# Row sums of two query chunks on GpSimd instead of one, in a two-layer attention kernel, with the tail of layer 0 reordered

### Which function is being tuned?

```python
# x: (4, 256, 64, 64); n = 4096 positions; everything in float32
def layer0(x):                                  # q, k, v: 64 channels
    energy = einsum('bcn,bcm->bnm', q, k)
    att = softmax over all n*n entries of an image
    out = conv1x1(einsum('bcm,bmn->bcn', v, att), Wo, bo)
    return gamma * out + x
def layer1(x):                                  # q, k: 32 channels, v: 256
    energy = einsum('bdi,bdj->bij', q, k)
    attention = softmax(energy, axis=-1)
    return gamma * einsum('bcj,bij->bci', v, attention) + x
```

### What does the change do?

GpSimd sums the `prob` tiles of chunks 0 and 1, into two accumulators, and each sum waits for VectorE's `low1` of the same block. ScalarE's `sum_pair` of the 16 pairs of chunk 1 is gone, so these pairs wait for VectorE's reduction alone. The two pairs that stood ahead of step 0 move into steps 5 and 10, which take two pairs each. `turn_rows` writes to an energy bank and no longer to bank 6, and step 14's pair no longer waits for it. VectorE adds the two halves of an accumulator before TensorE sums it over the keys (4 small matmuls for each of two chunks in place of 16 for one). The scaling and adding of the outputs of chunks 0 and 1 goes to steps 35, 37, 40 and 42. GpSimd's memset of the ones rows moves into layer 0's last blocks, its low part of a value tile to step 4, and a cast to four columns on VectorE becomes a reduction. Layer 0's last projections and ScalarE's moves of them are placed at other blocks.

```diff
-WO_AT = {BLOCKS - 18: 0, BLOCKS - 13: 3, BLOCKS - 11: 4, BLOCKS - 9: 5, BLOCKS - 7: 6, BLOCKS - 5: 1, BLOCKS - 3: 2}
+ONES_AT = BLOCKS - AHEAD + 2
+WO_AT = {BLOCKS - 18: 0, BLOCKS - 13: 3, BLOCKS - 12: 4, BLOCKS - 8: 5, BLOCKS - 6: 6, BLOCKS - 4: 1, BLOCKS - 2: 2}
-WO_MOVE_AT = {BLOCKS - 6: 3, BLOCKS - 4: 4, BLOCKS - 2: 5, BLOCKS - 1: 6}
+WO_MOVE_AT = {BLOCKS - 10: 3, BLOCKS - 8: 4, BLOCKS - 6: 5, BLOCKS - 4: 6}
...
-FIRST_SUM_AT = PAIRS + 1
-FIRST_OUT_AT = PAIRS + 6
-Z_ORDER = [1, 0, 2, 3]
+DOUBLE = (5, 10)
+def pairs_of(step):
+    if step >= ROWS_AT:
+        return [g for g in [step + LEAD] if g < QC * GROUP]
+    first = GROUP + step + len([d for d in DOUBLE if d < step])
+    return [first, first + 1] if step in DOUBLE else [first]
+SUMMED = 2
+SUM_AT = 1
+SCALED_AT = {2 * PAIRS + 3: (0, 0), 2 * PAIRS + 5: (0, 1), 2 * PAIRS + 8: (1, 0), 2 * PAIRS + 10: (1, 1)}
+Z_ORDER = [0, 2, 1, 3]
...
@@ TensorE
-                    if n == NC - 1 and t == 1:
-                        pe.wait_ge(p1_vhi, NC - 1)
-                        if not values_on_pool(NC - 2):
-                            pe.wait_ge(*values_done(NC - 2))
-                        pair(GROUP, 6)
...
-            def step_pair(step):
-                g = step + LEAD
-                if g < QC * GROUP:
-                    pe.wait_ge(pair_free, g - GROUP)
...
+            def step_pair(g):
+                if g == GROUP:
+                    pe.wait_ge(p1_vhi, NC)
+                elif g <= SUMMED * GROUP:
+                    pe.wait_ge(pair_max, g - GROUP)
+                else:
+                    pe.wait_ge(pair_free, g - SUMMED * GROUP)
+                pair(g, 6)
+            def sum_over_keys(n, bank):
+                pe.wait_ge(sum_halves, n + 1)
+                for q in range(TPC):
+                    last = mm(ps[:, bank, q:q + 1], zacc(n)[:, q * P:(q + 1) * P], ones[:], start=True, stop=True)
+                last.then_inc(sum_keys, 1)
...
-                            pe.wait_ge(pair_free, (n + 1) * GROUP)
-                            turn_rows(n + 1, 6)
+                            pe.wait_ge(s1_prob, step + 1)
+                            turn_rows(n + 1, spare)
...
-                    if u == ROWS_AT and not final and step + LEAD < QC * GROUP:
-                        pe.wait_ge(rows_in, n + 2)
-                        step_pair(step)
+                    if len(pairs) == 2:
+                        step_pair(pairs[1])
             turn_rows(0, 4)
-            pe.wait_ge(pair_free, 1)
-            pair(GROUP + 1, 6)
@@ ScalarE
-            sum_pair(GROUP, 6)
...
-                if SLOTS <= step < PAIRS + SLOTS:
+                if SLOTS <= step < SUMMED * PAIRS + SLOTS:
                     act.wait_ge(s1_sum, step - SLOTS + 1)
...
-            sum_pair(GROUP + 1, 6)
-                    if step + LEAD < QC * GROUP:
-                        sum_pair(step + LEAD, 6)
+                    for g in pairs_of(step):
+                        if g >= SUMMED * GROUP:
+                            sum_pair(g, 6)
@@ GpSimd
+                if i == ONES_AT:
...
+                    nc.gpsimd.memset(ks[K1:K1R, :].bitcast(F32), 1.0).then_inc(ones_set, 1)
...
-            nc.gpsimd.memset(ks[K1:K1R, :].bitcast(F32), 1.0).then_inc(ones_set, 1)
-            pool.wait_ge(ones_set, 1)
-            low_values1(NC - 2)
-            for u in range(PAIRS):
-                pool.wait_ge(s1_prob, u + 1)
+            for step in range(SUMMED * PAIRS):
+                n, u = divmod(step, PAIRS)
+                if step == SLOTS:
+                    low_values1(NC - 2)
+                pool.wait_ge(s1_lo, step + 1)
...
@@ VectorE
-                nc.vector.tensor_copy(neg_rows[:, :, 0], row_neg[:]).then_inc(rows_hi, 1)
+                nc.vector.tensor_reduce(neg_rows[:, :, 0], units, AX.X, ALU.min).then_inc(rows_hi, 1)
...
-                        if u == ROWS_AT:
-                            low1(u + 1, n)
-                        reduce_pair(step + LEAD, 6)
+                    if pairs:
+                        reduce_pair(pairs[0], 6)
...
-                    if step == FIRST_OUT_AT:
...
-                        add_out(0)
+                    if step in SCALED_AT:
+                        scale_late(*SCALED_AT[step])
...
-            reduce_pair(GROUP, 6)
             low1(0, 0)
-            reduce_pair(GROUP + 1, 6)
```

More of the change, by code:

```diff
@@ L163, with summed_at @@
 ROWS_AT = 14
-FIRST_SUM_AT = PAIRS + 1
-FIRST_OUT_AT = PAIRS + 6
-Z_ORDER = [1, 0, 2, 3]
+DOUBLE = (5, 10)
[8 more added lines that the diff above has]
+Z_ORDER = [0, 2, 1, 3]
 def z_count(n):
     return Z_ORDER.index(n) + 1
+def summed_at(step, after):
+    n, u = divmod(step, PAIRS)
+    return n - 1 if u == after and 1 <= n <= SUMMED else None
 BQK0, BQK1, BO0, BV1, G0, G1, BV0, BQK0S, NPC = 0, 1, 2, 4, 6, 7, 8, 9, 10
@@ L203, in build, with zacc, raw @@
         att = sb("att", [P, N], F32)
-        zacc = att[:, 0:WIDE]
+        def zacc(n):
+            return att[:, n * 3 * WIDE:(n * 3 + 1) * WIDE]
         zrow = att[:, 2 * WIDE:3 * WIDE].rearrange("p (s n) -> p s n", s=2)
-        raw = att[:, WIDE:2 * WIDE].rearrange("p (h n) -> p h n", h=CT)
+        def raw(n):
+            return att[:, (1 - n % 2) * WIDE:(2 - n % 2) * WIDE].rearrange("p (h n) -> p h n", h=CT)
         xhi = phi[:, :, :].rearrange("p s (k n) -> p s k n", k=CT)
@@ L253, in build @@
         rz = sb("rz", [P, TPC], F32)
-        rzg = sb("rzg", [P, 2, TPC], F32)
+        rzg = sb("rzg", [P, QC, TPC], F32)
         z_dram = nc.dram_tensor("z_dram", (QC, P, TPC), F32, kind="Internal").ap()
@@ L376, in build @@
         s1_first = sem("s1_first")
-        first_sum = sem("first_sum")
-        first_scaled = sem("first_scaled")
+        sum_halves = sem("sum_halves")
+        sum_keys = sem("sum_keys")
+        late_scaled = sem("late_scaled")
         s1_av = sem("s1_av")
@@ L438, in z_over @@
                 sp.wait_ge(z_scale, z_count(n))
-                sp.dma_start(z_dram[n], rzg[:, n % 2, :]).then_inc(z_out, 16)
-                sp.wait_ge(z_out, 16 * z_count(n))
+                sp.dma_start(z_dram[n], rzg[:, n, :]).then_inc(z_out, 16)
+                sp.wait_ge(z_out, 16 * (n + 1))
                 if n >= 2:
@@ L445, in z_over, with store @@
                              z_dram[n].rearrange("q t -> (q t)").partition_broadcast(P)).then_inc(z_in, 16)
[L447 to L451, removed]
+            def store(n):
                 for k in range(CT):
@@ L455, in _ @@
                     sp.dma_start(out[:, n, k, :], xs[:, n, k, :]).then_inc(out_stored, 16)
+            z_over(0)
+            z_over(1)
+            store(0)
+            z_over(2)
+            store(1)
+            z_over(3)
+            store(2)
+            store(3)
             sp.wait_ge(out_stored, 16 * QC * CT)
@@ L741, in chunk1 @@
                     step = n * PAIRS + u
+                    pairs = pairs_of(step)
+                    spare = 2 * (u % 2)
                     if u + 1 < PAIRS or not final:
@@ L748, in chunk1 @@
                             pe.wait_ge(s1_prob, step)
+                        if summed_at(step, SUM_AT + 1) is not None:
+                            pe.wait_ge(z_recip, z_count(n - 1))
                         if u + 1 == PAIRS:
@@ L767, in chunk1 @@
                                     last = attend1(u, n, part, lo, j, k)
-                                if k == 0 and lo == 0 and part is phi:
-                                    step_pair(step)
+                                if k == 0 and lo == 0 and part is phi and pairs:
+                                    step_pair(pairs[0])
                             if k == 0 and u == PAIRS - 1:
@@ L780, in chunk1 @@
                                 last = attend1(u, n, part, lo, j, k)
-                            if part is phi and lo == 0 and j == 0 and u != ROWS_AT:
-                                step_pair(step)
+                            if part is phi and lo == 0 and j == 0 and pairs:
+                                step_pair(pairs[0])
                         if part is phi and lo == 0 and u == ROWS_AT and not final:
-                            pe.wait_ge(pair_free, (n + 1) * GROUP)
-                            turn_rows(n + 1, 6)
+                            pe.wait_ge(s1_prob, step + 1)
+                            turn_rows(n + 1, spare)
+                        if part is phi and lo == 1 and summed_at(step, SUM_AT) is not None:
+                            pe.wait_ge(s1_prob, step + 1)
+                            sum_over_keys(n - 1, spare)
                     last.then_inc(s1_av, 1)
-                    if u == ROWS_AT and not final and step + LEAD < QC * GROUP:
-                        pe.wait_ge(rows_in, n + 2)
-                        step_pair(step)
+                    if len(pairs) == 2:
+                        step_pair(pairs[1])
             turn_rows(0, 4)
-            pe.wait_ge(pair_free, 1)
-            pair(GROUP + 1, 6)
             pe.wait_ge(rows_in, 1)
```

(92 more changed lines are left out.)

4 lines of the change are left out of this document (1 added, 3 removed).

### Where does the old version spend its time?

One profiled execution on the slowest core, in us unless ns is written; L12 is line 12 of the kernel. 1 busy time (PEld: TensorE's weight loads), 2 busy tenths in 40 slices (PEclk: granted clock), 3 DMA queues, 4 the chain that ended last, 5 costly groups with the idle time before them and its releaser, 6 DMA issues.

```text
span 644.0 us, 7098 instructions; the slowest of 8 cores (637.3 to 644.0 us)
## 1 busy us (share of the span) xinstructions
PE 588.7 (91%) x2510; PEld 455.6 (71%) x2510; DVE 514.5 (80%) x631; ACT 504.6 (78%) x696; POOL 237.0 (37%) x108
## 2 busy tenths in 40 slices
PE   4998999999999999988788967999899989999996
PEld 3786777777777777745467945777687867887885
DVE  3899999999999999997499866999567676666334
ACT  4986999999999999997475526778577868886553
POOL 0951555556565656552044454566100000000000
PEclk9999999999999999998897976999899999999999
DMA  8200000000000000072000000000100010002000
GB/s 239 76 1 1 0 1 1 2 0 1 0 2 0 1 0 2 0 193 69 0 1 2 0 1 0 1 1 0 18 17 33 1 42 8 0 2 49 2 0 34
DMA packets 5364, 12.86 MB, mean 20 GB/s; under 512 B 1232, under 2 KB 1488, under 8 KB 5328
## 3 DMA queue, kind: packets, MB, share of 16 engines
q1 hardware_dynamic: 5328, 12.40, 6.7%
HBM read 10.29 MB, written 2.11 MB: 19 GB/s over the span
## 4 chain that ended last, share of the span: by engine, by line
PE 40%; ACT 30%; DVE 17%; issue 10%; DMA 1%; POOL 0%; SPq 0%; DVEq 0%; ACTq 0%; POOLq 0%
PE ps L715 21%; ACT phi L863 13%; ACT xs L855 6%; ACT ring_values L855 5%; DVE plo L1315 5%; DVE unit_neg L1225 4%; PE ps L709 3%; PE ps L615 3%; PE ps L472 3%; ACT prob L855 3%; PE ps L561 2%; PE ps L522 2%; PE ps L541 2%; PE ps L668 2%; DVE first_neg L1219 1%
## 5 line engine op out<-in xcount | busy, mean ns | idle before, releaser
L1315 DVE TENSOR_TENSOR plo<-prob,phi 128x1024 fp32r<-128x1024 f32 x64 | 99.4, 1554 | 38.0 <-ACT prob L972 38.0
L541 PE MATMUL ps<-phi,v_low 128*128 128x512 f32 x256 | 108.4, 424 | 10.8 <-POOL plo L1042 7.6
L522 PE MATMUL ps<-ks,qs 128*128 128x512 f32 x256 | 102.5, 400 | 1.0 <-DVE v_low L1089 0.8
L541 PE MATMUL ps<-plo,v_low 128*128 128x512 f32 x256 | 101.5, 397 | 0.0
L522 PE MATMUL ps<-v_low,qs 128*128 128x512 f32 x256 | 100.7, 393 | 0.0
L965 ACT ACTIVATE phi<-ps 128x1024 fp32r<-128x1024 f32 x64 | 65.5, 1023 | 36.9 <-PE ps L709 36.9
L1225 DVE TENSOR_REDUCE unit_neg<-ps 128x1 f32<-128x1024 f32 x48 | 58.6, 1221 | 42.9 <-PE ps L615 42.9
L931 ACT ACTIVATE ps<-ps,unit_neg 128x1024 f32<-128x1024 f32 x48 | 52.2, 1088 | 37.4 <-DVE unit_neg L1225 37.4
L541 PEld LDWEIGHTS ps<-phi,v_low 128*128 128x128 f32 x256 | 48.7, 190 | 36.9 <-POOL plo L1042 18.4
L715 PE MATMUL ps<-phi,v_low 128*128 128x512 f32 x256 | 71.5, 404 | 2.8 <-DVE att L1373 1.5
L715 PE MATMUL ps<-phi,v_high 128*128 128x512 f32 x256 | 70.3, 400 | 0.0
(11 more groups left out here) (146 smaller groups left out, 1170.8 us busy)
## 6 DMA issues: line engine op xcount, KB each, us to landing
xs<-x_in SPq DMA_DIRECT2D x16, 512.0 KB, 5.7
y_out<-xs SPq DMA_DIRECT2D x8, 256.0 KB, 2.1
att<-z_dram SPq DMA_DIRECT2D x4, 256.0 KB, 4.2
att<-w_parts SPq DMA_DIRECT2D x1, 384.0 KB, 11.9
att<-w_parts SPq DMA_DIRECT2D x1, 256.0 KB, 4.3
wo0s<-w_o SPq DMA_DIRECT2D x1, 128.0 KB, 11.5
ident<-identity SPq DMA_DIRECT2D x1, 64.0 KB, 8.2
z_dram<-rzg SPq DMA_DIRECT2D x4, 2.0 KB, 1.4
```

The costliest lines, as they stand in the source:

```text
L522: last = mm(dst[:, j, :], qs[:, t * P:(t + 1) * P], k0[:, cols(n)], start=k0 is ks, stop=k0 is k0lo)
L541: last = mm(ps[:, n % 2, :], v0[:, 2 * u + j, :], part[:, i % SLOTS, j * BANK:(j + 1) * BANK], start=u == 0 and j == 0 and part is phi, st ...
L1315: nc.vector.tensor_tensor(plo[:, u % SLOTS, :], prob[:, u % SLOTS, :], phi[:, u % SLOTS, :].bitcast(F32), ALU.subtract).then_inc(s1_lo, 1)
```

### How long did it take before?

| what | before |
|---|---|
| time, median of 3 runs (range) | 644.63 us (642.99 to 645.52) |
| profiled execution: its time, and the span of its slowest core | 645.77 us, 644.0 us |
| busy share of PE, DVE, ACT, POOL | 91%, 80%, 78%, 37% |
| PE busy and granted clock, 376 to 384 us | 1.93 of 8 us, 0.74 |
| PE busy and granted clock, 384 to 392 us | 4.41 of 8 us, 0.50 |
| PE busy, 440 to 460, 520 to 540, 580 to 600 us | 17.99, 16.76, 18.90 of 20 us |
| from one pair reduction to the next, chunk 1 (509.39 to 513.12) | 3.73 us |
| the same in chunk 0 (430.02, 434.06, 437.78) | 4.04 and 3.72 us |

### What was expected?

The prediction took layer 1's steps to be bound by TensorE and its waits as what could be won: 9 + 2 - 2 + 7 + 1 + 2 = 19 us, so 626 us, between 616 and 636.

### Faster or slower?

The edit saved 3.3% of the run time.

The changed kernel took 622.8 us (median of 4 runs, 622.41 to 623.2) against 645.08 us before (4 runs on the same chip, 642.99 to 645.52 us and one of 661.71, which the ratio leaves out; the median of the other three is 644.63): a ratio of 0.9665, with a 95% interval of 0.964 to 0.969. The profiled execution's slowest core spans 620.6 us, against 644.0 us.

What follows compares the result with a forecast made beforehand.

Steps and rivals of the forecast that it cites:

- The start of the steps: Start of layer 1's steps: TensorE's waits of 4.40 and 3.33 us and a 2.32 us cast go; 9 us believed.
- less 1 us for the two pairs that now stand in steps 5 and 10: Steps 5 and 10: the two moved pairs cost 1 us, taken off the 12 us counted at the start.
- Chunk 0's low parts: Chunk 0: with GpSimd's sum behind VectorE's low part, mean steps of 3.88 us become 3.73; 2 us won.
- Chunk 1: Chunk 1: the alternation of low part and sum is new there; 2 us charged as a loss.
- has hardly any slack: Chunk 1's steps: the new alternation of low part and sum leaves almost no spare time, charged at 2 us.
- The edges of the chunks: Chunk edges: 3 us won at steps 29 to 33, 3 at the first edge, 1 at the third.
- the outputs: Outputs spread over chunk 2: 1 us won.
- Layer 0's tail: Layer 0's tail: ScalarE's moves of projections, 0.91 us each in the chain, moved earlier; 2 us won.
- The forecast's way to a slower kernel: Over 32 steps: GpSimd's sums delay VectorE's reductions, 4.7 us a step, about 28 us lost, 654 us; slower 0.03.

### Why the time fell by 22 us, and where the forecast of 626 us was right and wrong

The main cause is TensorE's waiting ahead of layer 1's step 1: of 19.3 us that the median core gained, 16.4 lie there, 10.0 us between the first rows and step 1, 4.6 us in layer 0's tail, and 1.8 us between the two. Part of it was paid back: steps 1 to 13 take 2.9 us more than before. Two things keep that from being more: ScalarE is out of the chain of the early pairs (with its sums put back, steps 1 to 13 took 54.0 us and not 49.9), and GpSimd's sum runs behind VectorE's low part (with the old order, 51.6 us). The pairs' new place alone, on the kernel before, took 648.9 us against 645.6 us: it won 9.0 us at the start, lost 10.9 us in steps 1 to 13 and made the kernel 3.3 us slower.

Undone one at a time in the changed kernel (622.8 us), the old places of layer 0's projections gave 631.0 us, ScalarE's 16 sums put back 627.2 us, GpSimd's old order 626.9 us, and the two pairs put back ahead of step 0 gave 625.9 us. No single part explains 22 us. These losses add up to 19.8 us, but that they come near it proves nothing: ScalarE's sums, GpSimd's order and the double steps act on each other in chunk 0, and the changes at the chunk edges were not undone by themselves.

**The start of the steps** (forecast: 12 us of waits and half clock, 9 us net after the two pairs moved). The waits were read rightly: the stretch from the first rows to step 1 took 18.7 us and now takes 8.7, and the one ahead of the rows gave another 1.8, 11.8 us in all. Of the 10.0 us, 7.5 are the pairs' place: with them put back, waiting for VectorE alone, the stretch took 16.2 us. What failed is the step "less 1 us for the two pairs that now stand in steps 5 and 10". It priced the pairs as four matmuls. With the pairs put back, steps 1 to 13 took 44.8 us, against 49.9 us with the double steps: 5.1 us. The first double step cost 3.9 us of them and the second 1.1. The two pairs of a step use the same two banks, so the second pair, and the next step's behind it, waits for a reduction that in turn waits for VectorE's other work. At step 5 this meets GpSimd's low part of a value tile, moved to step 4 (VectorE's low part stands 3.40 us behind it, and the next two 2.50 us). TensorE then stops for 1.71 us, and from 399 to 402 us the granted clock is 0.51, the lower of its two levels, 1.2 GHz. At step 10, where the low parts take 1.22 us, it stops for 0.40 us. That the value tile makes the difference between the two is read from this trace; it was not tried by itself. With this, the start is worth 6.7 us net where 9 were forecast.

**Chunk 0's low parts** (forecast 2 us won). Right in size: the 12 steps from 1 to 13 come to 44.8 us without double steps, 3.73 us each, against 47.0 us before. With the sum behind the low part, most low parts take 1.22 us where they took 2.67 and 2.98 in turn, with steps of 3.72 and 4.04 us. A short low part is not needed for it: in the kernel without double steps, the low parts of ten blocks took 1.9 to 3.4 us, and the steps still took 3.73 us on average. The Trainium skill's page "SBUF — State Buffer", section "Who interferes with whom", says that VectorE and GpSimd share one pair of ports under an exclusive lock, that an instruction of VectorE with two SBUF inputs contends with one of GpSimd that reads SBUF, and that a `tensor_reduce` never does. The trace agrees with the first two: low parts end about 1.1 us after the sum they overlap, near their 1.22 us alone. Reductions take 1.22 us whether or not a sum runs, which fits the third, but these reductions read PSUM and so don't test it.

**Chunk 1** (forecast 2 us lost). Wrong, but small: steps 18 to 29 went from 42.6 to 41.1 us, 11 steps of 3.73 us each. The step that failed is "has hardly any slack", priced at 2 us: the low part and the sum, 1.2 and 2.4 us, fit a step of 3.73 us with no loss. The 1.5 us gained are the scaling and adding of chunk 0's output, which left these steps (before, steps 22 and 23 took 1.5 us more than two others); moved to steps 35 to 42 it costs nothing, as steps 34 to 45 take 41.1 us after and 41.0 before.

**The edges of the chunks** (forecast 3, 3 and 1 us, and 1 us for the outputs). Measured: 4.2 us at the first, 1.3 us at the second, and a loss of 1.3 us behind step 34. At the second, steps 29 to 33 went from 19.2 to 17.0 us, and the step behind them took 0.9 us more. At the last edge VectorE now sums chunk 3's shares right ahead of the scaling that frees TensorE's banks, and TensorE waits 1.84 us there, where it had waited 1.10 (timelines after and before):

```profile
564.11 1.18 PE L743 MATMUL ps<-phi,v_low 128*128 128x512 f32 x4 [1.84 <-DVE att L1413]
...
587.79 1.17 PE L715 MATMUL ps<-phi,v_low 128*128 128x512 f32 x4 [1.10 <-ACT phi L965]
```

That is 0.7 of the 1.3 us; the rest was not followed. Together with the 1.5 us of chunk 1 the edges give 5.7 us of the 8 forecast. None of these parts was undone by itself, so what does what at the edges stays open.

**Layer 0's tail** (forecast 2 us). This term was mis-sized: the step took the chain's 0.91 us moves as the measure, but TensorE's idle time there was 5.8 us, in waits of 2.4, 2.2 and 1.3 us, on some cores with a slower clock behind them. With the old places put back in the changed kernel the tail took 8.2 us more. Against this stands a cost that the forecast left out: the memset moved into the tail holds a cast of VectorE up for 3.03 us, where it takes 0.69, and TensorE for 3.24 us. Put back behind the value tiles, it brings the kernel to 620.9 us, and layer 1's first input from 315.7 to 313.2 us. So of the tail's 7.1 us (320.3 to 313.2) the memset takes back 2.5, and 4.6 us are left on the median core. The Trainium skill's page "SBUF — State Buffer", same section, also says that VectorE's casts can use both port pairs and then block fully against GpSimd, while an instruction with two SBUF inputs doesn't contend with GpSimd's writes alone. The trace agrees: beside the memset, which reads nothing, the two-input subtraction took its usual 1.23 us and the cast ended 0.55 us after the memset.

**The slowest core.** Not in the forecast: before, cores 0 and 3 spanned 644 us and the median core 639.1. About 2.5 of these 5 us are there at layer 1's first input, as between 301 and 310 us the granted clock was 0.71 and 0.70 on these two and 1.00 on the others; 2 us more come before the first rows, where the clock between 348 and 354 us was 0.72 on these two and 1.00 on the others. It was so in other runs too: in each of the 20 runs of the kernel before beside the experiments, at least one core spanned over 643 us while another spanned under 640. After, all cores lie within 2.1 us. That adds about 4 us to the gain of the slowest core. What took the spread away is not shown. The waits in the tail alone don't make it: with them put back in the changed kernel, the granted clock from 300 to 312 us was 0.86 on all cores alike, and these spanned 626.3 to 629.1 us.

The time lies 3 us below the forecast. Against the terms forecast, the start of the steps gave 6.7 us for 9, chunk 0's order 2.2 for 2, chunk 1 and the outputs 1.5 for a loss of 1, the edges 4.2 for 7, the tail 4.6 for 2, and the slowest core about 4 for nothing. The sum came near because these errors cancel, which was luck; that the gain lies in TensorE's waits, most of it ahead of step 1, was read rightly. The forecast's way to a slower kernel, reductions in series with sums, did not occur in steps 18 to 29 of chunk 1, where no reduction was delayed by a sum. In chunk 0 a short form of it did, in steps 4 to 6, behind the low parts of 3.40 and 2.50 us.

### What carries over to other kernels?

- Work moved out of an idle stretch is free only where it lands with slack on every engine of its chain. Price a second tile through the same banks as a full round trip of matmul, reduction and release, not as its matmuls: here 0.47 us of matmuls cost 3.9 us where VectorE was late and 1.1 us where it wasn't.
- Where VectorE and GpSimd alternate on tiles in SBUF, let the one that TensorE waits for go first, and hang the other on its end and not on their common input. Look also at small or one-off instructions on GpSimd: a memset of two partitions took 3.51 us, and moving it out of layer 0's tail won about 2 us.
- When ranking waits, list TensorE's idle time by releaser over each stretch; the chain of waits showed 0.9 us pieces of what was 5.8 us of idle time.

### What did the runs show of the hardware that was not expected?

- The same program's cores differ by whether a short wait is followed by a slower clock. Before, waits of equal length (2.4 and 2.2 us) were followed by a clock of 0.71 on core 0 and 1.00 on core 1, and the slowest core set the time. With the same waits in the changed kernel, the clock was 0.86 from 300 to 312 us on all 8 cores.
- GpSimd's memset of 4096 columns on two partitions took 3.51 us, longer than its sum of two 128x1024 tiles (2.40 us).
- A cast of four columns on VectorE took 2.32 us while GpSimd ran a subtraction of 2.35 us. In the changed kernel a reduction that gives the same four columns took 0.18 us, but with GpSimd idle; neither was measured the other way.
